# A decoder block on eight cores: the first half of each top-32 search over pairwise maxima, the scores less their maximum made on TensorE, and a new hand-out order

## The chip, the cores and the metric

The program runs on the 8 cores of one Trainium2 chip. Each core computes 4 of the 32 sequences and shares nothing with the others. The metric is the device time of the slowest core in microseconds (us), as the median of several runs. Engines are named as in the profile: PE is TensorE (PEld its weight loads), DVE is VectorE, ACT is ScalarE, POOL is GpSimd, SP is SyncE.

## The reference, cut to what matters

Each sequence has 128 tokens of 128 channels. Three stages follow each other, each with a residual and a layer norm: a gated mixer with a scan along the sequence, cross attention with 16 heads of 8 channels, and a quantised feed-forward layer of 512 hidden units. The change is in the attention:

```
scores = einsum('bhqe,bhke->bhqk', Q, K) / sqrt(E)      # 128 x 128 for each sequence and head
top_k = max(16, L // 4)                                 # 32
top_vals, top_idx = lax.top_k(scores, top_k)
sparse = full_like(scores, -inf).at[..., top_idx].set(top_vals)
A = softmax(sparse, axis=-1)
context = einsum('bhqk,bhke->bhqe', A, V)
```

So of each row of 128 scores the 32 largest are kept. The other two stages are untouched in what they compute.

## The kernel before, in words

**Units.** A core has 4 sequences x 16 heads. Two heads of a sequence (HG = 2) are a unit, so there are 32 units. Unit u passes through these steps, each of which runs on one engine:

- `scores` (PE, L1680): one f32 matmul of 128x256 into `ps_scores`; `scores_copy` (ACT, L1271) copies it into slot u mod 8 of `sc_sb`.
- `top` (DVE, `top_round`, L828): four rounds. In each, for both heads, MAX8 (L843) takes the 8 largest of what is left into `top`, and MATCH_REPLACE8 (L863, with a short MATCH_VALUE_LOAD ahead of it) overwrites them with -3e38 in `rest`. The last round has no replace. `top.n` in the order is round n mod 4 of unit n div 4. The first round signals `top8_ready`, the fourth `topk_done`.
- `gaps` (POOL, L768): the scores less the 32nd value. `turn_gaps` (PE, L1695) transposes them into `ps_rank`, `signs` (ACT, L1300) takes sign and square, `rank` (PE, L1717) counts by two bf16 matmuls how many ties stand in front, `barred` (ACT, L1308) turns that into zero for kept scores and a positive number for the others.
- `falls` (POOL, L778): the scores less the row's maximum, into `fall`. `weigh` (PE, L1705) opens `ps_probsT` with a bf16 matmul by zeros and adds the two transposed heads of `fall` by f32 matmuls against the identity. `bar_rest` (PE, L1726) adds -32768 times the barred mask, `exps` (ACT, L1323) takes the exponential, `times_v` (PE, L1750) multiplies by the values.

Unit 31 is finished in another way (`probs_last`, L990): DVE masks and scales its exponentials itself, and PE transposes them.

**Single banks.** `ps_rank` and `ps_probsT` exist once: `turn_gaps` of a unit waits for `barred` of the one before, `weigh` for `exps` of the one before. `gap`, `fall`, `signT`, `nonzeroT` and `barredT` have two buffers each.

**Order.** Every engine runs its instructions strictly in the order of the list `ORDER` (L110), a written-out list of some 820 steps. The mixer of sequence 0 comes first (mostly on DVE and ACT), then the units start. The mixers of sequence 1 and of sequences 2 and 3, the weights' quantisation and the feed-forward layers (groups: sequences 0 and 1, sequence 2, sequence 3) are strewn between the units. The last group's feed-forward layer ends the program.

**Fillers.** `warm` (`keep_busy`, L1466), `idle` (`keep_going`, L1476) and `pad` (`add_zeros`, L1482) are bf16 matmuls of 128x256 whose results nobody needs; `pad` adds zeros into `ps_probsT`. They only keep TensorE running.

**DMA.** SP issues ten loads at the start and three stores of the result; ACT issues one load. None of them is in question here.

Of the kernel before, what the change touches and what calls it, by code (L numbers as in the profile page):

```python
# [95 lines left out]
def head_masks():  # L96
# [23 lines left out]
    top.2 scores.1 conv.2 top.3 scores_copy.1 conv_sigmoid.1 top.4 gaps.0 conv_exp.2 silu.1 top.5 project_dt.1  # L120
    falls.0 scores.2 top.6 conv_cap.2 project_values.1 dt_exp.1 scores_copy.2 weigh.0 top.7 v_copy.1 dt_cap.1
    scores.3 k_copy_low.1 top.8 gaps.1 turn_gaps.0 project_gate.1 softplus.1 v_attn_copy.0 falls.1 top.9 signs.0
    rope.1 gate_exp.1 top.10 k_copy_high.1 pad.0 mixer_residual.1 rank.0 v_attn_copy.1 cum.1 scores_copy.3 vin.1
# [1810 lines left out]
```

## Time and profile before

| | |
|---|---|
| time, median of 3 runs | 137.38 us (136.01 to 137.49) |
| span of the profiled execution, slowest core | 135.6 us |
| spans of the other cores in it | 134.0 to 135.6 us |
| instructions | 3339 |

The span runs from the first to the last instruction of a core. The page states no time of its own for the profiled execution besides its span; the median of the runs is 1.8 us above the span, and that much is taken to lie around it. In the busy times an instruction counts from its start to its end, although the next one can start before that end; so the distance between two starts, read from the timeline, tells better what one costs its engine.

### The profile page before, as it was taken

How to read it: one execution, taken by the hardware profiler on the slowest of the kernel's cores; microseconds unless marked ns; L12 is line 12 of the kernel's file. 1: busy time of each engine (PE TensorE's matmuls, PEld its weight loads, DVE VectorE, ACT ScalarE, POOL GpSimd, SP SyncE). 2: the span in 40 equal slices, each digit the busy share in tenths (PEclk: the TensorE clock that was granted, in tenths of full speed). 3: DMA queues.
4: the chain of work that ended last, by engine and by line, in shares of the span. 5: the costliest groups of instructions: out<-in, count | busy, mean ns of one | idle time of the engine just before them, and what ended most of it. 6: DMA issues, size and time to landing. Idle time of an engine off the chain costs nothing.

```text
span 135.6 us, 3339 instructions; the slowest of 8 cores (134.0 to 135.6 us)
## 1 busy us (share of the span) xinstructions
PE 119.6 (88%) x847; PEld 93.2 (69%) x847; DVE 117.2 (86%) x696; ACT 110.3 (81%) x361; POOL 87.9 (65%) x180
## 2 busy tenths in 40 slices
PE   5799989989867999999689998899999888898990
PEld 3577667768654967887477876777768767767770
DVE  5439498998999999999999999999999999993342
ACT  4268988998779689888998489979898999998651
POOL 7987357897799397997896348723848584450410
PEclk9999999999999999999998699999999999999998
DMA  3892000000000000000000000000000000010001
GB/s 70 166 265 85 2 5 5 0 0 0 0 2 5 0 0 0 2 0 7 0 0 0 5 2 2 2 0 0 5 2 0 0 5 0 2 39 2 5 0 39
DMA packets 3069, 2.46 MB, mean 18 GB/s; under 512 B 229, under 2 KB 2794, under 8 KB 3050
## 3 DMA queue, kind: packets, MB, share of 16 engines
q1 hardware_dynamic: 2906, 2.18, 6.5%
q8 instruction: 7, 0.11, 0.3%
q14 instruction: 12, 0.10, 0.3%
q10 hardware_dynamic: 144, 0.07, 0.2%
HBM read 1.99 MB, written 0.26 MB: 17 GB/s over the span
## 4 chain that ended last, share of the span: by engine, by line
PE 40%; ACT 24%; POOL 15%; DVE 9%; issue 9%; ACTq 0%; POOLq 0%
PE ps_probsT L1464 12%; PE ps_rank L1464 6%; PE ps_scores L1464 6%; PE ps_ctx L1464 5%; DVE top L843 4%; DVE rest L863 3%; ACT qT L1047 3%; PE ps_rank L1702 3%; ACT barredT L1313 3%; PE ps_e L1464 3%; PE ps_d L1464 3%; ACT prT L1330 2%; POOL fall L784 2%; ACT signT L1304 2%; POOL convdiag L656 2%
## 5 line engine op out<-in xcount | busy, mean ns | idle before, releaser
L843 DVE MAX8 top<-rest 128x8 f32<-128x128 f32 x192 | 45.9, 282 | 0.0
L863 DVE MATCH_REPLACE8 rest<-top,rest 128x128 f32<-128x128 f32 x130 | 35.0, 278 | 0.0
L784 POOL TENSOR_TENSOR fall<-sc_sb,top 128x256 f32<-128x256 f32 x31 | 19.5, 631 | 8.6 <-PE ps_probsT L1464 7.2
L774 POOL TENSOR_TENSOR gap<-sc_sb,top 128x256 f32<-128x256 f32 x31 | 19.1, 616 | 5.2 <-DVE top L843 2.7
L1464 PE MATMUL ps_scores<-kmaskT,qT 128*128 128x256 f32 x62 | 20.1, 407 | 0.1
L1464 PE MATMUL ps_probsT<-ident_sb,fall 128*128 128x128 f32 x124 | 19.5, 281 | 0.0
L1313 ACT ACTIVATE barredT<-ps_rank,cst 128x256 bf16<-128x256 f32 x31 | 14.7, 474 | 3.9 <-PE ps_rank L1464 3.0
L1464 PEld LDWEIGHTS ps_probsT<-ident_sb,fall 128*128 128x128 f32 x124 | 16.9, 198 | 0.9 <-issue 0.5
L863 DVE MATCH_REPLACE8 rest<-top,sc_sb 128x128 f32<-128x128 f32 x64 | 17.2, 277 | 0.0
L1464 PEld LDWEIGHTS ps_ctx<-vaug,prT 128*128 128x128 f32 x120 | 15.4, 191 | 0.6 <-ACT prT L1330 0.2
L843 DVE MAX8 top<-sc_sb 128x8 f32<-128x128 f32 x64 | 15.1, 278 | 0.7 <-ACT sc_sb L1047 0.7
L1464 PE MATMUL ps_ctx<-vaug,prT 128*128 128x9 f32 x120 | 15.0, 244 | 0.0
L1464 PE MATMUL ps_probsT<-half,zeros 128*128 128x256 bf16 x56 | 12.4, 276 | 2.9 <-ACT prT L1330 2.1
L1330 ACT ACTIVATE prT<-ps_probsT 128x256 f32<-128x256 f32 x31 | 11.8, 380 | 3.7 <-PE ps_probsT L1464 3.5
L1306 ACT ACTIVATE nonzeroT<-signT 128x256 bf16<-128x256 bf16 x31 | 12.9, 417 | 1.0
L1702 PE MATMUL ps_rank<-ident_sb,gap 128*128 128x128 f32 x62 | 12.5, 284 | 1.3 <-ACT barredT L1313 1.2
L1047 ACT ACTIVATE sc_sb<-ps_scores 128x256 f32<-128x256 f32 x31 | 11.7, 377 | 1.6 <-PE ps_scores L1464 1.6
L1304 ACT ACTIVATE signT<-ps_rank 128x256 bf16<-128x256 f32 x31 | 11.9, 384 | 0.7 <-PE ps_rank L1702 0.7
L1464 PEld LDWEIGHTS ps_probsT<-half,zeros 128*128 128x128 bf16 x56 | 5.8, 105 | 7.4 <-issue 4.0
L1464 PEld LDWEIGHTS ps_scores<-kmaskT,qT 128*128 128x128 f32 x62 | 9.6, 195 | 1.4 <-issue 1.0
L863 DVE MATCH_VALUE_LOAD rest<-top,rest 128x8 f32 x130 | 10.3, 79 | 0.0
L1702 PEld LDWEIGHTS ps_rank<-ident_sb,gap 128*128 128x128 f32 x62 | 7.2, 145 | 3.8 <-issue 2.8
(334 smaller groups left out, 282.4 us busy)
## 6 DMA issues: line engine op xcount, KB each, us to landing
w_sb<-in_w SPq DMA_DIRECT2D x2, 256.0 KB
wts<-in_weights SPq DMA_DIRECT2D x2, 192.0 KB, 5.2
win_sb<-in_in_proj_w SPq DMA_DIRECT2D x1, 256.0 KB, 5.5
cst<-in_late SPq DMA_DIRECT2D x1, 204.5 KB, 5.5
x_sb<-in_x SPq DMA_DIRECT2D x1, 192.0 KB, 6.8
ctx_sb<-in_ctx SPq DMA_DIRECT2D x1, 192.0 KB, 7.1
out<-out_sb SPq DMA_DIRECT2D x1, 128.0 KB, 1.9
out<-out_sb SPq DMA_DIRECT2D x2, 64.0 KB, 1.6
```

Of the source, the lines that this page charges most:

```text
L656: st.done(g_.tensor_scalar(convdiag[:, j, :], ident, convw[:, j:j + 1], None, ALU.mult))
L774: g_.tensor_tensor(gap[:, u % MARKS, :, :], sc_sb[:, s, :, :], top[:, s, :, TOPK - 1:TOPK].broadcast_to([P, HG, S]), ALU.subtract)\
L784: g_.tensor_tensor(fall[:, u % MARKS, :, :], sc_sb[:, s, :, :], top[:, s, :, 0:1].broadcast_to([P, HG, S]), ALU.subtract)\
L843: ins = v.max(top[:, s, j, 8 * r:8 * r + 8], left(j))
L863: ins = v.match_replace(rest[:, u % RESTS, j, :], top[:, s, j, 8 * r:8 * r + 8], left(j), TAKEN)
L1047: return a.activation(out_, in_, ACT.Identity, bias=bias, scale=scale)
L1304: a.activation(signT[:, n, :], ps_rank[:, GAP_AT], ACT.Sign).then_inc(q["signs_made"], 1)
L1306: a.activation(nonzeroT[:, n, :], signT[:, n, :], ACT.Square).then_inc(q["nonzero_made"], 1)
L1313: a.activation(barredT[:, u % MARKS, :], ps_rank[:, RANK_AT], ACT.Relu, bias=rank_from)\
L1330: ins = a.activation(out_, in_, ACT.Exp, scale=SCALE)
L1464: return t.matmul(out_, lhsT, rhs, start=start, stop=stop)
L1702: ins = t.transpose(ps_rank[:, token(j)], gap[:, u % MARKS, j, :], ident)
```

## The change

**Pairwise split rows.** For units 1 to 30 a new buffer `split` takes the place of `rest`. `highs` and `lows` (DVE) make, from the two halves of each row of 128 scores, the 64 pairwise maxima and the 64 pairwise minima. They work on up to two units at once (units 2 and 3, 4 and 5, ...; units 1 and 30 alone), so there are 16 of each. Rounds 1 and 2 of the search run on the 64 maxima, rounds 3 and 4 on all 128 (what is left of the maxima, and the minima). Units 0 and 31 are searched as before.

**Scores less their maximum.** `falls`, its buffers and the matmul by zeros are gone. `weigh` computes the transposed scores on PE from the same keys and queries as `scores`, and adds minus the maximum by a matmul of the broadcast maximum against minus the identity. Only this second part waits for `top8_ready`.

**Fillers.** `pad` (25 matmuls) is gone, `idle` falls from 56 to 16 matmuls; `warm` keeps its counts.

**Forms.** POOL's `tensor_scalar` instructions with one operation, and two with the pairs (mult, min) and (max, add), are written with two operations as (mult, add) or (min, max) instead. One memset of POOL is gone, and one 128x128 constant (`minus`) is added.

**Order.** `ORDER` is written anew. On DVE, rounds of two neighbouring units now alternate; at the start `x_turn.0` stands further ahead of `xs.0`; the last steps of sequence 2's feed-forward layer move behind the last search.

```diff
-IDLE = (9, 12, 5, 2, 6, 1, 3, 4, 1, 3, 3, 2, 5,)
-PAD = (9, 4, 2, 2, 2, 6,)
+HALF, BATCH = S // 2, 2
+IDLE = (2,) * 8
...
-    xs.0 setup_idents.0 squares.0 rms.0 setup.0 warm.0 x_turn.0 warm.1 xs_turn.0 xn.0 conv.0 warm.2 ctx_turn.0
+    warm.0 setup_idents.0 squares.0 x_turn.0 setup.0 warm.1 rms.0 xs.0 xs_turn.0 warm.2 ctx_turn.0 warm.3 xn.0
...
+    highs.24 scores.28 top.90 barred.20 clip_x2.0 exps.19 turn_gaps.21 x2_round.0 weigh.20 top.91 signs.21 top.96
+    gaps.22 bar_rest.20 rank.21 scores_copy.28 top.100 xq_turn.0 times_v.19 barred.21 top.94 scores.29 exps.20
...
+    barred.25 out_spread.0 turn_gaps.26 top.111 on_turn.1 weigh.25 highs.28 signs.26 gaps.27 lows.28 attn_residual.1
+    top.112 oT_copy.1 rank.26 bar_rest.25 scores_copy.30 attn_out.1 barred.26 top.113 exps.25 turn_gaps.27
...
-    attn_rstd.1 bar_rest.28 times_v.27 out.0 falls.29 top.121 turn_gaps.29 exps.28 signs.29 attn_offset.1 idle.10
-    weigh.29 top.122 rank.29 x2.1 times_v.28 barred.29 top.123 clip_x2.1 top.124 neg_max.30 x2_round.1 idle.11
+    top.127 barred.30 inverse.3 bar_rest.30 sum_of_top.31 probs.31 normalise.3 on_turn.2 exps.30 oT_copy.2 x2.1
+    probs_turn.31 attn_out.2 probs_turn.32 times_v.30 exps.31 clip_x2.1 exps.32 times_v.31 x2_round.1 times_v.32
...
-                self.e.tensor_scalar(out_[:, c], in_[:, c], EXP_CEIL, None, ALU.min).then_inc(m[g].sem(ready), 1)
+                self.e.tensor_scalar(out_[:, c], in_[:, c], EXP_CEIL, 0.0, ALU.min, ALU.max).then_inc(m[g].sem(ready), 1)
...
-                    g_.tensor_scalar(hu[part_], hr[part_], MAGIC + 127.0, None, ALU.min)\
+                    g_.tensor_scalar(hu[part_], hr[part_], MAGIC + 127.0, MAGIC - 128.0, ALU.min, ALU.max)\
...
-            def falls(u):
-
-                s = u % SLOTS
-                g_.wait_ge(q["top8_ready"], u + 1)
-
-                wait(g_, q["probsT_ready"], u - MARKS + 1)
-                g_.tensor_tensor(fall[:, u % MARKS, :, :], sc_sb[:, s, :, :],
-                                 top[:, s, :, 0:1].broadcast_to([P, HG, S]), ALU.subtract)\
-                    .then_inc(q["falls_made"], 1)
...
+                if r == 0:
+                    wait(v, q["probsT_ready"], u - SLOTS + 1)
                 if r == 0 and u > 0:
-                    v.wait_ge(q["scores_copied"], u)
+                    if split_in_two(u):
+                        v.wait_ge(q["highs_made"], u // BATCH + 1)
+                    else:
+                        v.wait_ge(q["scores_copied"], u)
+                if r == ROUNDS // 2 and split_in_two(u):
+                    v.wait_ge(q["lows_made"], u // BATCH + 1)
 
                 def left(j):
-                    return rest[:, u % RESTS, j, :] if r > 0 else sc_sb[:, s, j, :]
+                    if split_in_two(u):
+                        return split[:, u % PAIRED, j, 0:HALF if r < ROUNDS // 2 else S]
+                    return rest[:, j, :] if r > 0 else sc_sb[:, s, j, :]
...
+            def halves(u, op, at, made):
+
+                which = batch(u)
+                v.wait_ge(q["scores_copied"], which[-1])
+                wait(v, q["topk_done"], which[-1] - PAIRED + 1)
+                s, p, n = u % SLOTS, u % PAIRED, len(which)
+                v.tensor_tensor(split[:, p:p + n, :, at], sc_sb[:, s:s + n, :, 0:HALF], sc_sb[:, s:s + n, :, HALF:S],
+                                op).then_inc(q[made], 1)
...
             def weigh(u):
 
-                t.wait_ge(q["falls_made"], u + 1)
...
-                mm(ps_probsT[:, 0:HG * S].rearrange("p (j s) -> p j s", j=HG), zeros[:, :],
-                   half[:, :].unsqueeze(1).broadcast_to([P, HG, S]), stop=False)
                 for j in range(HG):
-                    mm(ps_probsT[:, token(j)], fall[:, u % MARKS, j, :], ident, start=False, stop=False)
+                    mm(ps_probsT[:, token(j)], kmaskT[:, b, first + j, :], qT[:, b, quadrant, :],
+                       start=(j == 0), stop=False)
+                t.wait_ge(q["top8_ready"], u + 1)
+                for j in range(HG):
+                    mm(ps_probsT[:, token(j)], top[:, u % SLOTS, j, 0:1].broadcast_to([P, P]), minus[:, :],
+                       start=False, stop=False)
```

## Rows read from the trace of the kernel before

**Rows 1.** The page, part 1: busy time, share of the span, instructions.

```profile
PE 119.6 (88%) x847; PEld 93.2 (69%) x847; DVE 117.2 (86%) x696; ACT 110.3 (81%) x361; POOL 87.9 (65%) x180
```

**Rows 2.** Spans and granted clock of the cores.

```profile
core 0: 134.2 us, clock 1.000
...
core 5: 135.6 us, clock 0.985
core 6: 134.0 us, clock 0.999
```

**Rows 3.** Windows, core 5: PE, PEld, DVE, ACT, POOL busy, PEclk, DMA.

```profile
20.00:116.00 96.00, 87.82 (x629) 69.08 (x627) 94.66 (x597) 83.66 (x265) 69.24 (x118) 0.98 0.01 2
108.00:116.00 8.00, 6.67 (x55) 5.36 (x55) 8.00 (x53) 7.80 (x31) 5.88 (x13) 1.00 0.01 2
```

**Rows 4.** Timeline of DVE, one unit: start, length, engine, line, operation.

```profile
35.10 0.47 DVE L843 MAX8 top<-sc_sb 128x8 f32<-128x128 f32 x2
35.48 0.07 DVE L863 MATCH_VALUE_LOAD rest<-top,sc_sb 128x8 f32 x1
...
35.99 0.47 DVE L843 MAX8 top<-rest 128x8 f32<-128x128 f32 x2
...
38.20 0.47 DVE L843 MAX8 top<-sc_sb 128x8 f32<-128x128 f32 x2
```

**Rows 5.** Groups by line and shape, DVE: the costliest.

```profile
L843 DVE MAX8 top<-rest 128x8 f32<-128x128 f32 x192 | 45.9, 282 | 0.0
```

**Rows 6.** Groups by line and shape, DVE: one operation at two widths.

```profile
L984 DVE TENSOR_SCALAR hu<-ps_scores 128x512 f32<-128x512 f32 x1 | 0.7, 691 | 1.3 <-PE ps_scores L1464 1.3
...
L882 DVE TENSOR_SCALAR xnp<-ps_rank 128x128 f32<-128x128 f32 x1 | 0.3, 292 | 1.0 <-PE ps_rank L1498 1.0
```

**Rows 7.** Timeline, first unit of the mixer: two-input operations of DVE, one of POOL.

```profile
10.40 0.28 DVE L903 TENSOR_TENSOR ra<-ps_b,cst 128x128 f32<-128x128 f32 x1
10.60 0.28 DVE L904 TENSOR_TENSOR rb<-ps_b,cst 128x128 f32<-128x128 f32 x1
...
11.65 0.56 DVE L546 TENSOR_TENSOR step_sum<-cc 128x124 f32<-128x124 f32 x1
...
11.61 0.46 POOL L533 TENSOR_TENSOR vin<-vrot,dt_ 128x128 f32<-128x128 f32 x1
```

**Rows 8.** Groups by line and shape, POOL: the costliest.

```profile
L784 POOL TENSOR_TENSOR fall<-sc_sb,top 128x256 f32<-128x256 f32 x31 | 19.5, 631 | 8.6 <-PE ps_probsT L1464 7.2 <-DVE top L843 1.2
L774 POOL TENSOR_TENSOR gap<-sc_sb,top 128x256 f32<-128x256 f32 x31 | 19.1, 616 | 5.2 <-DVE top L843 2.7 <-PE ps_rank L1702 2.3
L748 POOL TENSOR_SCALAR hu<-hr 128x512 f32<-128x512 f32 x3 | 4.4, 1489 | 4.8 <-ACT hr L1047 4.8
```

**Rows 9.** Timeline of PE: one unit between two copies.

```profile
98.42 0.27 PE L1464 MATMUL ps_probsT<-half,zeros 128*128 128x256 bf16 x1
98.53 0.61 PE L1464 MATMUL ps_probsT<-ident_sb,fall 128*128 128x128 f32 x4
98.97 0.27 PE L1464 MATMUL ps_rank<-signT,by_sign 128*128 128x256 bf16 x1
```

**Rows 10.** Timeline of DVE and PE, the first 6 us.

```profile
4.23 0.35 DVE L874 SCALAR_TENSOR_TENSOR xs<-x_sb,rms,vec 128x128 f32<-128x128 f32 x1 [1.18 <-ACT rms L1080]
...
4.37 0.77 PE L1464 MATMUL ps_c<-ident,x_sb 128*128 128x128 f32 x2 [1.43 <-POOLq L635]
...
5.14 0.42 PE L1498 MATMUL ps_rank<-ident_sb,xs 128*128 128x128 f32 x1
```

**Rows 11.** Windows of core 5, columns as in rows 3: around the clock's fall.

```profile
64.00:68.00 4.00, 2.80 (x22) 1.94 (x21) 4.00 (x28) 3.94 (x16) 3.64 (x5) 1.00 0.00 0
...
72.00:76.00 4.00, 3.92 (x21) 3.14 (x20) 4.00 (x27) 2.62 (x8) 2.20 (x5) 0.68 0.00 0
```

**Rows 12.** Timeline of DVE, core 5: the end.

```profile
123.35 0.49 DVE L998 SCALAR_TENSOR_TENSOR masked<-rest,ex 128x128 f32<-128x128 f32 x2 [1.43 <-ACT ex L1319]
...
133.24 0.41 DVE L966 TENSOR_SCALAR out_sb<-ps_d,mv,rs 128x128 f32<-128x128 f32 x1 [0.60 <-ACT rs L1080]
```

More of the change, by code:

```diff
@@ L120 @@
[L120 to L123, printed above, removed]
-    barred.0 pad.1 scores.4 top.11 conv_sigmoid.2 cap_cum.1 bar_rest.0 top.12 ctx_turn.2 decay.1 exps.0
@@ new lines @@
+    weigh.0 dt_cap.1 scores_copy.3 rope.1 top.7 v_attn_copy.0 softplus.1 highs.2 scores.4 conv_sigmoid.2
+    project_gate.1 cum.1 turn_gaps.0 top.8 scores_copy.4 vin.1 signs.0 top.9 scores.5 cap_cum.1 rank.0 decay.1
+    gate_exp.1 lows.2 k_copy_low.1 gaps.1 mixer_residual.1 chunk_cum.1 top.12 scores_copy.5 silu.2 barred.0 top.10
+    scores.6 decays.1 chunk_decay.1 turn_gaps.1 project_dt.2 highs.4 gate_cap.1 chunk_exps.1 scores_copy.6 state.1
+    gate_sigmoid.1 scores.7 top.16 seed.1 bar_rest.0 signs.1 carry_cum.1 top.13 rank.1 carry.1 v_attn_copy.1 exps.0
@@ new lines @@
+    top.11 k_copy_high.1 top.14 mix.1 gaps.2 weigh.1 mx_copy.1 barred.1 top.20 gated.1 dt_exp.2 bar_rest.1
+    project_out.1 scores_copy.7 top.15 turn_gaps.2 exps.1 top.17 mixer_sum.1 weigh.2 signs.2 mixer_mean.1 highs.6
+    gaps.3 lows.4 mixer_spread.1 rank.2 dt_cap.2 ctx_turn.2 times_v.0 top.24 mixer_rstd.1 times_v.1 barred.2 top.28
+    mixer_offset.1 quantise_w1.0 ctxT_copy.2 bar_rest.2 turn_gaps.3 x1.1 top.18 project_kv.2 signs.3 x1_turn.1
+    idle.0 top.29 rank.3 x1T_copy.1 v_attn_copy.2 top.21 project_q.1 exps.2 barred.3 weigh.3 top.19 q_copy.1 lows.6
@@ new lines @@
+    top.47 rank.9 gaps.10 scores_copy.15 highs.12 project_out.2 gaps.11 barred.9 highs.14 top.48 mixer_sum.2
+    turn_gaps.10 times_v.6 signs.10 top.52 times_v.7 mixer_mean.2 quantise_bias.0 rank.10 top.53 mixer_spread.2
+    fold.0 top.49 barred.10 exps.8 idle.3 lows.12 mixer_rstd.2 turn_gaps.11 weigh.9 lows.14 signs.11 mixer_offset.2
+    top.56 rank.11 x1.2 top.50 bar_rest.9 exps.9 x1_turn.2 ctx_copy.0 top.51 weigh.10 barred.11 top.60 x1T_copy.2
+    gaps.12 inverse.0 bar_rest.10 top.61 residual.1 turn_gaps.12 project_q.2 exps.10 residual.2 top.57 signs.12
@@ new lines @@
+    bar_rest.17 gaps.18 on_turn.0 hidden_bias.0 idle.4 top.79 scores.25 oT_copy.0 turn_gaps.18 lows.20 exps.17
+    gaps.19 attn_out.0 scores_copy.25 top.81 times_v.16 signs.18 highs.22 times_v.17 attn_sum.0 top.82 rank.18
+    idle.5 scores.26 barred.18 attn_mean.0 top.88 attn_spread.0 turn_gaps.19 weigh.18 top.83 signs.19 top.92 gaps.20
+    bar_rest.18 rank.19 attn_rstd.0 top.93 exps.18 attn_offset.0 barred.19 top.86 scores_copy.26 turn_gaps.20
+    times_v.18 signs.20 top.89 scores.27 weigh.19 top.87 scores_copy.27 lows.22 x2.0 gaps.21 bar_rest.19 rank.20
@@ L812, in run @@
                     gaps(n)
-                elif step == "falls" and n < UNITS - 1:
-                    falls(n)
             masks()
@@ L862, in top_round @@
                         st.wait(found[j])
[L863 removed]
+                    ins = v.match_replace(after(j), top[:, s, j, 8 * r:8 * r + 8], left(j), TAKEN)
                     if r == ROUNDS - 1 and j == HG - 1:
```

191 lines of the change are left out of this document (90 added, 101 removed).

## The prediction, made before the changed kernel ran

> **What bounds the kernel now.** I read the page's busy shares first. PE, DVE and ACT are all above 80% [rows 1], so no share alone names the bound. The windows do: between 20 and 116 us DVE is busy 94.66 of 96 us and ACT 83.66 [rows 3]. DVE's timeline shows why. A unit's search takes from 35.10 to 38.20, that is 3.10 us, and the next begins at once; within it two MAX8 start 0.38 us before what follows, so one costs its engine 0.19 us, though its own duration is 282 ns [rows 4, 5]. 32 units at 3.10 are 99 us of a span of 135.6. Ahead of them lies the mixer of sequence 0 (17 us), behind them a tail of some 12 us.
>
> But DVE is not alone. On core 5 its last step waits 1.43 us for ACT's `ex` [rows 12], and this core's span is 135.6 us, while core 6, of higher mean clock, ends at 134.0 [rows 2]. On core 5 the granted clock fell from 2.4 to 1.2 GHz for part of 72 to 76 us (mean 0.68), some microseconds behind a stretch in which PE was busy only 2.80 of 4 us [rows 11]. So the chain behind the search (POOL, PE, ACT: the "back end") runs almost level with DVE; near the end ACT is busy 7.80 of 8 us [rows 3]. Whatever makes DVE faster pays only while the back end keeps up.
>
> **Halved rounds.** In units 1 to 30 two of four rounds run on 64 elements in place of 128. Each has two MAX8 and two MATCH_REPLACE8: 8 x 30 = 240 instructions, each 64 elements shorter. No row shows these at 64. Their price lies between no saving (all of it fixed) and half of the 0.19 us, 0.095 each: 0 to 22.8 us. The nearest row for a slope is one DVE operation at two widths: 691 ns at 512, 292 at 128, so 1.04 ns an element [rows 6]. 64 x 1.04 = 67 ns, times 240 = **-16.0 us**. It lies between the ends, and I take it; for the range 55 to 75 ns, -13 to -18. MATCH_VALUE_LOAD stays. The shorter instruction uncovers waits: a replace needs the maxima of its own head. With 0.19 - 0.067 = 0.125 us a MAX8, the pair takes 0.25 us and the first one's result is there after 0.282 - 0.067 = 0.215 us. It just fits, so nothing is added.
>
> **Highs and lows.** 16 of each. 28 of them cover 256 elements (two units), 4 cover 128. The nearest row: two two-input operations of 128 elements start 0.20 us apart [rows 7]. With 128 more elements at 1.04 ns it is 0.33 us. 28 x 0.33 + 4 x 0.20 = **+10.0 us**. The ends are 28 x 0.20 + 4 x 0.20 = 6.4 (width free) and 28 x 0.40 + 0.8 = 12.0 (nothing fixed).
>
> The Trainium skill, page "VectorE: DVE Perf Modes", section on the TRN2 errata, gives an fp32 `tensor_tensor` (N+151)/0.96 ns, and its section on the DRAIN says that the next operation does not issue until the pipe is empty. By that, an estimate from the page, the 32 operations would cost 28 x 0.42 + 4 x 0.29 = 13.0 us and the kernel 3.0 us more than I say; the trace's two starts 0.20 us apart, with durations of 0.28 us [rows 7], speak against the second rule.
>
> **Collisions with POOL.** `step_sum` (two SBUF inputs, 124 elements) took 0.56 us, twice the 0.28 of `rb`, and it ended 0.14 us after POOL's `vin`, which ran from 11.61 to 12.07 [rows 7]. So DVE stood until POOL's instruction was over, then ran its elements. `rb` has an input in PSUM, and so shows nothing of this; MAX8 has one input, and 192 of them average 282 ns beside a busy POOL [rows 5]. `highs` and `lows` are of the exposed kind. Ends: no wait at all, or each waits out a whole `gap`: 32 x 0.616 = 19.7 us [rows 8]. In between, from the busy shares: POOL is busy 69.24 of 96 us [rows 3], less 19.5 for `falls` [rows 8]. `gap` fills 19.1 of 96 us, a chance of 0.20 of meeting one, with half of 0.616 to wait: 0.06 us. The rest of POOL's work is 30.6 us, and I estimate 23 once the forms below are shorter: 0.24 x 0.2 us = 0.05. So 0.11 us x 32 = **+3.5 us**.
>
> The Trainium skill, page "SBUF — State Buffer", Terms, calls this an exclusive lock on a port pair that is held for a full instruction, against a DVE operation with two SBUF inputs while GpSimd reads SBUF; the trace agrees in `step_sum`.
>
> **Head.** `xs` ends at 4.58, but PE turns it only at 5.14, since `x_turn` waited 1.43 us for POOL's identities and started at 4.37 [rows 10]. In the new order `x_turn` stands well ahead of `xs` and both identities use the shorter form. Between 0 and 0.56 us; I take **-0.5 us**. Loads are not moved.
>
> **PE.** Per unit the zeros (0.11 us from start to start) go, and two more f32 matmuls come. The pair of `fall` took from 98.53 to 98.97, 0.44 us [rows 9]; keys by queries at the same width has the same number of passes. 31 x (0.44 - 0.11) = +10.2 us; 25 pads and 40 idles at 0.11 go: -7.2. Net +3.0 us on PE, which stood idle 8.2 of 96 us [rows 3]: taken at nothing. If that cover is gone it costs 3.0 us.
>
> **POOL.** It loses 19.5 us of `falls`, and its 7.2 us of waits for PE [rows 8]. `hu` took 1489 ns at 512 elements [rows 8] in the form that is given up. I expect under half. POOL isn't on DVE's path, so this is worth nothing directly; it shortens the back end (`weigh` no longer waits for POOL) and the collisions. The added wait, of `top` on `probsT_ready` eight units back, stands behind weights long done: nothing. `highs` waits for two score copies in place of one; the copies run ahead in eight slots: nothing.
>
> **ACT.** Nothing removed. At the 97% of 108 to 116 us its 83.66 us would fit into 86, ten fewer than the 96 they have [rows 3]; the search asks for 2.5 fewer. Steps of sequence 2's feed-forward move behind the search, where DVE's tail takes some 12 us. I take them as hidden; if they are late, up to 1.5 us.
>
> **Sum.** -16.0 + 10.0 + 3.5 - 0.5 = -3.0 us. Against the profiled span: 132.6 us. With the 1.8 us around it, which also leads from the span to the median: **134.4 us**.
>
> **Rivals.**
> - *Few collisions, and the lag gone.* If `highs` and `lows` mostly start right behind a fourth round, before POOL's gap (14 of the 32 do so by the order), the 3.5 fall to about 1. If the looser back end also takes away the 1.43 us of wait on the slowest core [rows 12]: 134.4 - 2.5 - 1.4 = 130.5 us. For it: `falls` and POOL's slow forms go. Against: the back end has more f32 work on PE.
> - *The back end becomes the bound.* Each unit's marks go through one bank (turn, signs, square, rank, barred), ACT and PE run strictly in order, and core 5 already ended with ACT late. Then DVE's 2.5 us show up as waits for ACT and PE: 137 us.
> - *Slower: POOL's lock.* Mechanism: the `gap` released by a fourth round is queued when a pair such as `highs.24` behind `lows.22` issues, and holds up the second. The sum has 6.5 us left before collisions, so from 6.5/32 = 0.20 us of mean wait on the kernel is slower; at half a gap on top of a queue, 0.35 each, it is 137.4 - 6.5 + 11.2 = 142.1 us.
> - *Slower: the clock.* 65 fillers go. A stretch with PE busy 2.80 of 4 us went ahead of the fall on core 5, and it cost 1.4 us (135.6 against core 6's 134.0, less 0.2 of other difference) [rows 2, 11]. Three more such falls on one core: 138.6 us. Against: the fillers' time is more than replaced by real matmuls.
> - *It doesn't do what it says.* If MAX8 and replace don't get shorter with the row, +13 us: 150 us.
>
> **How the numbers follow.** Two percentages decide the verdict: about 1% (1.4 us) is what a measurement of this kernel tells from no change. The forecast's own case (132.6 to 136.0) has 0.48. The better case has 0.22, the back end 0.17, the lock 0.07, the clock 0.03, the fixed cost 0.03. Faster by over 1% (below 136.0): 0.48 + 0.22 + 0.02 of the back end's case = 0.72. Within 1%: the back end's other 0.15. Slower: 0.13. The range reaches from the better case to where the back end takes everything and its late tail a little: 130.4 to 138.0.
>
> **What would show it.** Right: MAX8 at 64 elements near 215 ns, rounds 1 and 2 at about 0.64 us; 32 two-input operations, those of 256 elements starting the next within 0.33 us or, where a `gap` runs, up to 0.6 later; the search from its first MAX8 to its last shorter by some 2.5 us; PE turning `xs` by 4.7 us. Wrong: gaps on DVE that end with ACT's score copies or PE (the back end), a `highs` group with a mean far above 0.6 us (the lock), or stretches of halved clock that are more than one on a core.

## The result, and the profile of the changed kernel

The changed kernel takes 138.24 us (median of 20 runs, 137.06 to 140.9), the kernel before 137.10 (20 runs beside it). Ratios, and the medians over cores below, are of each kernel's faster runs, those within 1.5% of its fastest and with the two halves of the chip level (18 of the 20 here, only 4 of the 14 of e14). The ratio is 1.0088, 95% interval 1.0063 to 1.0113: slower by just under 1%. The forecast was 134.4, with a range up to 138.0. It missed by 3.8 us and on the wrong side.

The profiled execution of the changed kernel took 137.06 us. Page, part 1 and the chain of part 4 (core 4, the slowest):

```profile
PE 122.0 (90%) x875; PEld 100.0 (74%) x875; DVE 114.9 (85%) x728; ACT 110.5 (82%) x361; POOL 61.4 (45%) x149
...
PE 55%; ACT 21%; issue 10%; POOL 6%; DMA 3%; DVE 2%; SPq 1%; ACTq 0%; POOLq 0%
```

Beside [rows 1], DVE lost 2.3 us, POOL 26.5, and PE gained 2.4. DVE has 2% of the chain. Groups of the changed kernel by line and shape:

```profile
L853 DVE MAX8 top<-split 128x8 f32<-128x64 f32 x120 | 20.7, 216 | 0.0
...
L873 DVE MATCH_REPLACE8 split<-top,split 128x64 f32<-128x64 f32 x120 | 24.2, 210 | 0.0
...
L886 DVE TENSOR_TENSOR split<-sc_sb 128x256 f32<-128x256 f32 x28 | 12.7, 483 | 0.6 <-ACT sc_sb L1072 0.6
...
L784 POOL TENSOR_TENSOR gap<-sc_sb,top 128x256 f32<-128x256 f32 x31 | 20.7, 672 | 17.4 <-DVE top L853 16.4 <-ACT gate L1080 0.8
...
L758 POOL TENSOR_SCALAR hu<-hr 128x512 f32<-128x512 f32 x3 | 1.8, 614 | 5.0 <-ACT hr L1072 4.9
```

So the pieces came out as forecast: 216 ns for a MAX8 at 64 elements (215 forecast), a quarter off MATCH_REPLACE8's 279 (210), `hu` at 614 ns against 1489 [rows 8]. What a pairwise operation costs its engine is read from starts, in DVE's timeline of the changed kernel, core 4:

```profile
59.80 0.83 DVE L886 TENSOR_TENSOR split<-sc_sb 128x256 f32<-128x256 f32 x1
60.56 0.34 DVE L853 MAX8 top<-split 128x8 f32<-128x64 f32 x2
...
63.15 0.76 DVE L886 TENSOR_TENSOR split<-sc_sb 128x256 f32<-128x256 f32 x2
63.82 0.35 DVE L853 MAX8 top<-split 128x8 f32<-128x64 f32 x2
```

Two of them take 0.67 us, 0.33 each, as forecast; one takes 0.76. Over all 28 the mean from start to start is 0.40. And yet the end stands. What happened to the search is in the same engine's timeline near its end, on core 7, the fastest, and in ACT's beside it:

```profile
114.78 0.48 DVE L853 MAX8 top<-split 128x8 f32<-128x128 f32 x2
117.86 0.49 DVE L853 MAX8 top<-sc_sb 128x8 f32<-128x128 f32 x2 [2.61 <-ACT sc_sb L1072]
...
117.38 0.38 ACT L1072 ACTIVATE sc_sb<-ps_scores 128x256 f32<-128x256 f32 x1
```

DVE was early at its last search and stood 2.6 us for ACT's `scores_copy.31`; it does on every core. It looks like a misplaced copy. The chain, followed back from the last instruction, says otherwise. By line, 92 to 118 us: core 6 before, then core 7 after:

```profile
by line: DVE rest L863 33.2%; DVE top L843 32.7%; issue 13.8%; POOL gap L774 7.0%; POOL fall L784 4.6%; PE ps_ctx L1464 3.1%; PE ps_probsT L1464 2.5%; PE ps_rank L1702 1.7%; POOL nmean L728 0.9%; PE ps_rank L1464 0.8%; POOL nb L734 0.3%; PO
```

```profile
by line: PE ps_probsT L1488 38.6%; PE ps_rank L1720 13.2%; PE ps_ctx L1488 13.0%; PE ps_scores L1488 7.8%; PE ps_rank L1488 7.8%; ACT barredT L1337 7.0%; PE ps_d L1488 4.2%; issue 3.3%; PE ps_b L1488 1.7%; ACT sc_sb L1072 1.4%; PE ps_e L148
```

On this core two thirds of the stretch belonged to the search before; afterwards nearly nine tenths belong to PE, one matmul released by the matmul before it. But core 6 is a core that kept its clock. The page of the kernel before is of core 5, and its part 4, which the prediction did not use, says:

```profile
PE 40%; ACT 24%; POOL 15%; DVE 9%; issue 9%; ACTq 0%; POOLq 0%
```

On that core nothing of the chain from 92 to 118 us is DVE's. And on core 6 nothing is between 20 and 64 us:

```profile
by line: PE ps_probsT L1464 13.1%; PE ps_ctx L1464 9.2%; issue 9.0%; PE ps_scores L1464 8.1%; POOL fall L784 5.3%; PE ps_d L1464 5.3%; ACT qT L1047 4.9%; PE ps_rank L1464 4.2%; PE ps_rank L1702 3.9%; POOL gap L774 3.0%; PE ps_e L1464 2.7%;
```

So the search set the time of before only from some 64 us on, and up to the end of it only on cores that kept their clock; elsewhere mostly PE, POOL and ACT (the back end) did already. In pieces (start, length, what; core 7 after):

```profile
100.88 1.00 PE ps_probsT L1488 x9
101.88 0.22 PE ps_rank L1488 x2
102.10 0.65 PE ps_d L1488 x4
102.75 0.06 issue
102.81 0.41 PE ps_rank L1720 x2
103.22 1.00 PE ps_probsT L1488 x9
```

The 1.00 us of `ps_probsT` is one unit: four matmuls of scores (0.44 from start to start), four of the maximum by -I (0.45), one of the bar. Before it was 0.11 + 0.44 + 0.11.

### The profile page after: what moved, and what is told of

It is laid out like the page before. It is cut to its first block, busy times and chain, and to the rows that moved or that the text cites. A ratio compares the mean times of both kernels' runs of the same rounds, so it can differ in the third digit from the quotient of the medians.

```text
span 135.3 us, 3420 instructions; the slowest of 8 cores (134.4 to 135.3 us)
## 1 busy us (share of the span) xinstructions
PE 122.0 (90%) x875; PEld 100.0 (74%) x875; DVE 114.9 (85%) x728; ACT 110.5 (82%) x361; POOL 61.4 (45%) x149
## 4 chain that ended last, share of the span: by engine, by line
PE 55%; ACT 21%; issue 10%; POOL 6%; DMA 3%; DVE 2%; SPq 1%; ACTq 0%; POOLq 0%
PE ps_probsT L1488 16%; PE ps_scores L1488 9%; PE ps_ctx L1488 7%; PE ps_rank L1488 7%; PE ps_rank L1720 6%; ACT barredT L1337 4%; PE ps_d L1488 4%; DMA wts<-in_weights 3%; PE ps_b L1488 3%; PE ps_e L1488 3%; ACT qT L1072 2%; ACT kmaskT L1072 2%; ACT signT L1328 1%; ACT sc_sb L1072 1%; PE ps_c L1488 1%
## 5 line engine op out<-in xcount | busy, mean ns | idle before, releaser
L853 DVE MAX8 top<-split 128x8 f32<-128x64 f32 (+1 forms) x240 | 48.2, 250 | 0.2 <-DVE split L873 0.2
L873 DVE MATCH_REPLACE8 split<-top,split 128x64 f32<-128x64 f32 (+1 forms) x180 | 40.4, 233 | 0.0
L1488 PE MATMUL ps_probsT<-qT,kmaskT 128*128 128x128 f32 x124 | 19.6, 280 | 0.4 <-ACT prT L1354 0.3
L1488 PE MATMUL ps_probsT<-minus,top 128*128 128x128 f32 x124 | 18.9, 275 | 0.0
L1488 PEld LDWEIGHTS ps_probsT<-qT,kmaskT 128*128 128x128 f32 x124 | 16.7, 191 | 1.5 <-ACT prT L1354 1.0
L1488 PEld LDWEIGHTS ps_probsT<-minus,top 128*128 128x128 f32 x124 | 16.3, 192 | 0.0
L873 DVE MATCH_VALUE_LOAD split<-top,split 128x8 f32 x180 | 14.7, 82 | 0.0
L886 DVE TENSOR_TENSOR split<-sc_sb 128x256 f32<-128x256 f32 (+1 forms) x32 | 13.7, 458 | 1.0 <-ACT sc_sb L1072 1.0
L1488 PE MATMUL ps_d<-half 128*128 128x256 bf16 x39 | 8.4, 356 | 1.1 <-POOL half L615 1.1
L1488 PE MATMUL ps_rank<-nonzeroT,by_nonzero 128*128 128x256 bf16 x31 | 8.5, 274 | 0.5 <-ACT nonzeroT L1330 0.5
```

The costliest lines, as they stand in the source:

```text
L853: ins = v.max(top[:, s, j, 8 * r:8 * r + 8], left(j))
L873: ins = v.match_replace(after(j), top[:, s, j, 8 * r:8 * r + 8], left(j), TAKEN)
L886: v.tensor_tensor(split[:, p:p + n, :, at], sc_sb[:, s:s + n, :, 0:HALF], sc_sb[:, s:s + n, :, HALF:S], op).then_inc(q[made], 1)
L1488: return t.matmul(out_, lhsT, rhs, start=start, stop=stop)
```

## Where the microseconds are, on cores that kept their clock

The last marks are ACT's `barredT` of unit 30. Core 6 before, core 7 after, units 29 and 30:

```profile
117.60 0.47 ACT L1313 ACTIVATE barredT<-ps_rank,cst 128x256 bf16<-128x256 f32 x1
...
122.03 0.46 ACT L1313 ACTIVATE barredT<-ps_rank,cst 128x256 bf16<-128x256 f32 x1
```

```profile
117.65 0.48 ACT L1337 ACTIVATE barredT<-ps_rank,cst 128x256 bf16<-128x256 f32 x1
...
120.59 0.46 ACT L1337 ACTIVATE barredT<-ps_rank,cst 128x256 bf16<-128x256 f32 x1
...
131.60 0.41 DVE L991 TENSOR_SCALAR out_sb<-ps_d,mv,rs 128x128 f32<-128x128 f32 x1 [0.79 <-ACT rs L1105]
```

Unit 30's marks are 1.4 us earlier; the last `out_sb` is where it was (131.63 on core 6 before). By these marks the tail is 1.4 us longer. But unit 29's marks are level, and from them to the last `out_sb` both kernels need 14.0 us: the order of before put unit 30's marks 4.4 us behind unit 29's, the new one 2.9. So the whole lead that was forecast, 3.0 us, is missing by unit 29, and how much of it is booked on the tail depends on the mark that is taken. The stores come on top: before, a first `out` left at 130.70, now both leave from 131.94 on, and the span is 134.4 against 134.0 [rows 2]. In the tail DVE and POOL of core 7 show where the lead of unit 30's marks goes:

```profile
126.36 0.61 DVE L1001 TENSOR_SCALAR q<-q 128x128 f32<-128x128 f32 x1
128.66 0.69 DVE L1009 TENSOR_SCALAR hu<-ps_scores 128x512 f32<-128x512 f32 x1 [1.68 <-PE ps_scores L1488]
...
126.28 0.61 POOL L758 TENSOR_SCALAR hu<-hr 128x512 f32<-128x512 f32 x1 [2.59 <-ACT hr L1072]
```

The second group's feed-forward (`hu` of POOL, `ffn_residual.1` of PE, a whole norm of ACT) now lies in the last one's path. Ahead of that, POOL's `on`, which lies on the chain in both kernels, starts at 121.48 in place of 120.40 and takes 0.71 us in place of 0.35. The clip of `q` took 0.61 us beside POOL's `hu`, 0.23 before; `hidden.2`, the last group's first feed-forward product, starts 1.20 us behind the transposition of `q` (core 7) where it started 0.74 behind it (core 6 before); the last `out_sb` waits 0.79 for ACT in place of 0.60.

The rest is in the spread over the cores. From the lists of spans and clocks, medians over the runs, for falls the mean (a "fall" is a core whose mean granted clock was under 0.991; dips to 0.993 to 0.998, which only the versions with the old order show, are not counted: on core 1 of before, 0.995, the dip lies behind 128 us, and the core is no further behind at its last `out_sb` than at its first MAX8):

| kernel | fastest core | slowest core | falls a run | ratio to before |
|---|---|---|---|---|
| before | 133.9 | 135.5 | 1.2 | 1 |
| changed | 134.3 | 136.5 | 3.2 | 1.0088 (1.0063 to 1.0113) |
| e1 copy 31 early | 134.6 | 136.8 | 2.8 | 1.0118 (1.0072 to 1.0164) |
| e2 full rows | 133.9 | 135.6 | 1.6 | 1.0010 (0.998 to 1.0039) |
| e3 falls on POOL | 138.2 | 140.2 | 7.5 | 1.0373 (1.0316 to 1.043) |
| e4 before, halved | 136.6 | 137.4 | 0.2 | 1.0173 (1.0115 to 1.023) |
| e5 before, scores twice | 141.6 | 142.7 | 0 | 1.0586 (1.053 to 1.0642) |
| e6 search 14 us shorter | 133.3 | 135.3 | 1.8 | 0.9978 (0.9954 to 1.0002) |
| e7 no maximum on PE | 133.1 | 137.6 | 4.0 | 1.0144 (1.011 to 1.0178) |
| e8 tail fillers | 134.3 | 136.1 | 0.5 | 1.0049 (1.0018 to 1.008) |
| e9 head and tail | 134.4 | 135.1 | 0 | 0.9996 (0.9972 to 1.0021) |
| e10 = e9, maximum in unit 30 only | 133.4 | 135.1 | 1.7 | 0.9968 (0.9939 to 0.9997) |
| e11 = e9, full rows | 133.9 | 134.8 | 0 | 0.9947 (0.9923 to 0.9972) |
| e13 = e11, tail reordered | 134.2 | 135.2 | 0 | 0.9999 (0.997 to 1.0028) |
| e14 = e13 and e10's edit | 134.6 | 135.9 | 2.2 | 1.0057 (1.0012 to 1.0101) |
| e15 = e9, pair 14 later | 134.2 | 135.0 | 0 | 0.9998 (0.9968 to 1.0027) |

## Experiments: is it the copy, the search, or the back end?

Theory 1 below is that the copy is misplaced, theory 2 that the back end is level with the search or bounds, theory 3 that cores lose their clock.

**e1, the copy moved.** The suspect that the trace names first.

```diff
+move(("scores", 31), ("rank", 27))
+move(("scores_copy", 31), ("exps", 26))
```

> The changed kernel with one edit: PE's scores.31 and ACT's scores_copy.31 stand as far ahead of top.124 in the written order as in the kernel before. Theory 1 (placement): the 2.6 us for which DVE waited for this copy before its last search go, nothing else takes their place, and the kernel is 2.0 to 2.6 us faster than the changed one: 0.990 to 0.994 of the kernel before. Theory 2 (the back end is level with the search): DVE's last round ends 2 us earlier, but DVE's last step then waits for ACT's ex or prT, and the end moves by less than 0.7 us: 1.004 to 1.009 of before. Theory 3 (clock): the slowest core is the one that lost its clock in a stretch; the wait goes and some core still shows 0.975 to 0.987, so about half of the gain is seen, 0.995 to 1.003.

1.0118, and the fastest core at 134.6, 0.3 later than in the changed kernel; no theory had it so slow, and theory 2 is nearest. Its profiled execution ran PE at half pace from end to end (span 227 us), so the next lines are from another execution of the same kernel, e12.

> A second look at e1_copy31_early, whose one profiled execution ran PE at half pace from end to end and can't be read. Theory 2 (the back end is level): DVE has no 2.6 us of wait for scores_copy.31, its last MAX8 of the search ends 2 us earlier than in the changed kernel, its step masked then waits 2 us or more for ACT's ex, and exps.29 stands at 119.8 to 120.3 as in both kernels.

DVE's timeline, core 4 of e12 (138.62 us):

```profile
118.12 0.48 DVE L861 MAX8 top<-rest 128x8 f32<-128x128 f32 x2
...
121.51 0.49 DVE L1031 SCALAR_TENSOR_TENSOR masked<-rest,ex 128x128 f32<-128x128 f32 x2 [2.40 <-ACT ex L1351]
```

The wait of 2.6 us is gone, the search ends 2.5 us earlier than on core 7 of the changed kernel, and DVE's next step stands 2.40 us for ACT's `ex`. The wait has moved from one place to another and the end has not come earlier, so the copy's place does not bound. Theory 1 falls.

**e6, a search 14 us shorter.**

```diff
-                        return split[:, u % PAIRED, j, 0:HALF if r < ROUNDS // 2 else S]
+                        return split[:, u % PAIRED, j, 0:HALF]
...
-                     "top": top_round, "highs": highs, "lows": lows}
+                     "top": top_round, "highs": highs}
```

> The changed kernel with all four rounds of a split unit on the 64 pairwise maxima, and the lows left out, so that a pair's second value is never found (the kept set differs); the last copy of the scores early. DVE has about 120 x 67 ns = 8 us and 6 us of lows less, 14 us in all. If the search bounded, the kernel would be 8 us or more faster: 0.94 of before or below. Theory P or A (the back end bounds): within 1 us of the changed kernel, 1.00 to 1.013 of before, and DVE gets 10 us and more of waits for ACT's score copies and for topk buffers.

DVE is busy 98.5 us in place of 114.9, and that brings the fastest core 1.0 us (134.3 to 133.3). DVE's waits, core 4, 16 to 122 us (total, times, longest):

```profile
DVE split L892 <- ACT sc_sb L1078: 13.0, 9, 4.1
DVE masked L1029 <- ACT ex L1349: 3.7, 1, 3.7
```

Nearly all of it turned into waits. This is the plainest answer: in the changed kernel the search does not bound.

**e2, full rows again.** `split_in_two` returns False, `rest` gets four buffers, and `highs` and `lows` go.

> The changed kernel with all four rounds on 128 elements again, and no pairwise maxima and minima; the order of the rest unchanged. DVE has 240 x 67 ns = 16 us more and 12 us less, so 4 us more. Theory 1 (placement, search bounds up to unit 30): the search ends about 4 us later, the wait of 2.6 us for scores_copy.31 closes up, so the end is 1.4 to 2 us later than in the changed kernel: 1.02 of before. Theory 2 (back end bounds): DVE's waits shrink and the time is that of the changed kernel within 0.7 us: 1.005 to 1.013 of before.

Neither: 1.0010, 0.8% faster than the changed kernel, though DVE has 2.7 us more to do (117.6 busy us). Theory 1's 1.02 is out, and theory 2 did not have it faster.

**e4, halved rounds alone, on the kernel before.**

> The kernel before with the halved rounds alone (highs and lows one after the other ahead of the first round of a pair of units; POOL's falls, PE's zeros, pads and idles, POOL's forms, and the rest of the order as before). Theory 1 (the forecast's sum holds where nothing is displaced): 16.0 less 12.0 less some collisions, 2 to 3 us faster: 0.978 to 0.985 of before. Theory 2 (the back end, with POOL's falls still in it, is level with the search): DVE gets waits for score copies or for ex, and the time is within 0.7 us of before: 0.995 to 1.005. Collisions with POOL (falls and gaps, 39 us of 96): a mean of highs and lows above 0.6 us would make it slower than before.

2.7 us slower on the fastest core and no better on any. The pairwise operations average 469 and 321 ns, below the 0.6 us that the expectation set for collisions with POOL, so these do not explain it. DVE waits 4.5 us for score copies (one of them 2.9) and PE 1.6 us for POOL's queue: a pair's `highs` need the second copy a unit early, and the order of before does not have it then. Part of this is my placing of the steps, so the run does not price halving as such.

**e5, the second product alone, on the kernel before.**

```diff
-                mm(ps_probsT[:, 0:HG * S]..., zeros[:, :], half[:, :]..., stop=False)
-                for j in range(HG):
-                    mm(ps_probsT[:, token(j)], fall[:, u % MARKS, j, :], ident, start=False, stop=False)
+                for j in range(HG):
+                    mm(ps_probsT[:, token(j)], kmaskT[:, b, first + j, :], qT[:, b, quadrant, :], ...)
+                for j in range(HG):
+                    mm(ps_probsT[:, token(j)], top[:, u % SLOTS, j, 0:1].broadcast_to([P, P]), minus[:, :], ...)
```

> The kernel before with the second product on PE in place of POOL's falls, the zeros and their turn; rows, pads, idles and the rest of the order as before. PE has 31 x 0.33 = 10.2 us more, and nothing is taken out for it. Theory 1 (search bounds; PE's 8.2 us of idle time between 20 and 116 take it nearly all): within 0.7 us of before, 0.995 to 1.005. Theory 2 (PE is level): PE runs late and the kernel is 2 us or more slower, 1.015 to 1.03. Theory 2b: the back end loses its wait for POOL, so where the last step waited for ex the kernel is up to 1.4 us faster, 0.990.

7.7 us slower, for 10.2 us more on PE: the largest effect in this study. PE's idle time of 8.2 us [rows 3] hid a quarter of it. That is nearly twice the most that theory 2 had (1.03, 4 us): what was idle time of PE was mostly not there to be filled. Nearly all of it is lost by unit 29's marks, 125.05 on core 5 against 117.60.

**e7, the other way: PE relieved.** The loop over the maximum by -I is left out.

> The changed kernel without the two products of the row maximum by -I in each unit's weigh: the exponentials are taken of scores without their maximum subtracted. PE has 31 x 0.22 = 6.8 us less, nothing else changes. Theory P: cores without a lost clock end 2.5 to 5 us earlier than 134.3, 0.97 to 0.99 of before; DVE's search shows no new waits and bounds next. Theory A (ACT bounds, PE has slack): within 0.7 us of the changed kernel.

The fastest core gains 1.2 us (133.1), not 2.5 to 5. (The expectation counts half of what is left out: the four matmuls of a unit take 0.45 us from start to start, 14 us in all.) With the same first MAX8, 16.73 us, unit 30's marks come at 118.93 on core 5 against 120.59 on core 7 of the changed kernel, 1.7 us earlier. The chain of core 1, 92 to 118 us, says why:

```profile
by line: issue 12.6%; ACT signT L1328 11.9%; ACT barredT L1337 8.6%; ACT nonzeroT L1330 8.4%; PE ps_ctx L1488 7.9%; PE ps_rank L1720 6.5%; PE ps_scores L1488 6.2%; ACT prT L1354 5.8%; PE ps_rank L1488 5.3%; PE ps_d L1488 4.8%; ACT junk L109
```

ACT takes over, with 53% of this stretch. So PE bounds the changed kernel, but ACT stands only 1.2 to 1.7 us behind: 14 us off PE bring no more. As a whole the kernel was 1.0144, slower than either theory had it: four cores a run fell, one profiled core to a mean clock of 0.938, and the slowest core decides.

**e3, the difference back on POOL in the changed kernel.**

> The changed kernel with POOL's falls, PE's zeros and their turn again in place of the second product (and the last copy of the scores early, as in e1_copy31_early). PE has 31 x 0.33 = 10.2 us less, POOL 19.5 us more. Theory P (PE's stream bounds the changed kernel, since it is level with the search): the cores without a lost clock end 2 to 4 us earlier than the 134.3 of the changed kernel, 130.5 to 132.5, and the kernel is 0.975 to 0.99 of before. Theory A (ACT and the marks' ring bound, PE has slack): within 0.7 us of the changed kernel, 1.005 to 1.013. Theory L (POOL's lock on the pairwise operations, with 39 us of POOL's two-input work beside them): highs and lows average above 0.6 us and the kernel is at 1.015 or above, as e4_before_halved was.

138.2 on the fastest core. Theories P and A are out. Theory L's time is met (1.015 or above), but not its condition. POOL's waits on core 1, 20 to 122 us:

```profile
POOL fall L806 <- PE ps_probsT L1513: 21.6, 20, 2.2
POOL gap L796 <- DVE top L877: 3.8, 5, 1.2
```

With two buffers, a `fall` placed early waits for PE two units back, and holds up every `gap` queued behind it on POOL; PE then waits 6.0 us for `gap`. `highs` and `lows` average 468 ns and not above 0.6 us, so theory L is out too, and 7.5 of 8 cores a run fall. It does not price PE's relief, and only shows what one queued wait does.

## Experiments: the clock in head and tail

In e2's profiled execution core 3 fell and core 1 did not, with the same start of the search (16.77 and 16.79 us). Windows (columns as in [rows 3]), core 3, then core 1:

```profile
124.00:128.00 4.00, 2.73 (x19) 1.40 (x18) 1.73 (x5) 2.42 (x6) 0.61 (x1) 0.91 0.00 0
128.00:132.00 4.00, 4.00 (x25) 2.94 (x24) 1.60 (x4) 1.45 (x7) 0.26 (x2) 0.50 0.02 4
```

```profile
124.00:128.00 4.00, 2.74 (x24) 1.64 (x22) 1.72 (x5) 2.42 (x6) 0.61 (x1) 1.00 0.00 0
128.00:132.00 4.00, 3.52 (x36) 2.92 (x34) 2.01 (x5) 2.06 (x9) 0.41 (x2) 1.00 0.02 4
```

PE has the same work on both, thin between 124 and 128 us; one core is then granted 1.2 GHz in place of 2.4 (0.50) and ends at 135.9 instead of 133.9. The changed kernel has the same 2.73 or 2.74 us there on all its cores. Before, PE was busy all of 124 to 128.

**e8, fillers there.**

```diff
-IDLE = (2,) * 8
+IDLE = (2,) * 6 + (7, 7)
```

> The changed kernel with 14 fillers in place of 4 in the stretch of 124 to 128 us, where PE is busy 2.74 of 4 us on every core (behind hidden.1, ahead of the third x2 turn). Theory 3 (the clock falls that make the changed kernel's slowest core 136.5 against 134.3 lie in the tail, behind this stretch): no core shows 0.987 or 0.975 any more in most runs, the slowest core is at 134.5 to 135.5, and the kernel is 0.992 to 1.002 of before. If the falls have another place: 1.005 to 1.013 as the changed kernel, or up to 0.5 us more for the fillers.

Falls go from 3.2 a run to 0.5, the ratio from 1.0088 to 1.0049 (the two intervals overlap; the expectation's own two ranges lie on either side). So most falls were in the tail. But cores of full granted clock still end anywhere from 134.3 to 136.5 (before: 133.9 to 134.6). That spread is in the head: on all eight cores of the changed kernel's profile the last `out_sb` starts 114.8 to 114.9 us behind the first MAX8, and the first MAX8 itself starts anywhere from 16.73 to 17.65. PE of the changed kernel, core 4, then core 7:

```profile
6.45 0.80 PE L1488 MATMUL ps_scores<-center,wts 128*128 128x128 f32 x2 [0.42 <-DMA wts<-in_weights]
...
8.11 1.49 PE L1488 MATMUL ps_d<-half 128*128 128x256 bf16 x6
```

```profile
5.79 0.64 PE L1488 MATMUL ps_scores<-center,wts 128*128 128x128 f32 x2
...
7.82 0.82 PE L1488 MATMUL ps_d<-half 128*128 128x256 bf16 x6
```

The same six fillers take 1.49 us on one and 0.82 on the other: core 4 still runs at half pace, and its first MAX8 is at 17.65 against 16.73. In the new head PE reaches the product of these weights at 5.79 us, where it came to it at 6.49 before (core 5, no wait), and on four of the eight cores they have not landed: these wait 0.34 to 0.69 us. But cores 3 and 5 do not wait and still spend 1.49 us on the six fillers. The head of [rows 10] is earlier by 0.63 us, and this is what follows it.

**e9, both.**

```diff
-WARM = (8, 1, 2, 2, 3, 6, 7, 5, 3, 2, 3, 18, 3, 9,)
-IDLE = (2,) * 8
+WARM = (8, 1, 2, 5, 1, 6, 7, 5, 3, 2, 3, 18, 3, 9,)
+IDLE = (2,) * 6 + (7, 7)
```

> The changed kernel with two edits of fillers: the 14 in the tail of e8_tail_fillers, and in the head three fillers moved from behind wqc.0 to ahead of it (5 and 1 in place of 2 and 3), so that PE is busy while it waits for the weights. Theory 3, now in two parts: a core on which these weights land late has PE idle 0.42 to 0.74 us near 6.0 us and runs its matmuls at half pace up to 9.4 or later, which costs it 0.9 us; a core that falls in the tail loses 2 us. With both covered, most cores end at 134.3 (the changed kernel's undisturbed ones) and the slowest at 134.6 to 135.3: 0.992 to 1.000 of before. If the head's part is another cause, full-clock cores stay at 134.3 to 136 as in e8_tail_fillers, 1.002 to 1.008.

Not one fall in 12 runs of 8 cores, slowest core 135.1, 0.9996. Theory 3 holds for the tail. For the head it holds by half: only one core of the eight still waits for `wts` (0.21 us, core 4), yet three spend 1.34 to 1.49 us on the six fillers, and the first MAX8 still starts anywhere from 16.73 to 17.56. So the slowest core gained, and the weights are not the only thing that decides when PE comes to full pace.

**e10, e11.** On top of e9: the maximum by -I in unit 30 alone (`HG if u >= FOLDED else 0`, more fillers); or full rows.

> e9_head_and_tail with the product of the maximum by -I in unit 30 alone, where the logarithm of the sum needs it; in units 0 to 29 the exponentials are taken of the scores themselves and the division by the sum makes it good (the guard against overflow is left out). PE has 30 x 0.45 = 13 us less by start to start (6.8 of product per 31 units by pairs), and 22 more fillers stand in the order against the stretches in which it then idles. Theory: PE level with ACT. As e7_no_minus, whose undisturbed cores ended at 133.1, ACT takes PE's place on the chain (13.9 of 26 us between 92 and 118): cores at 132.9 to 133.5, and with the falls covered the slowest at 133.5 to 134.5: 0.983 to 0.993 of before. If the fillers don't hold the clock: 1.0 to 1.015.

> e2_full_rows (no halved rounds, no highs and lows) with the fillers of e9_head_and_tail. Its undisturbed cores ended at 133.9 against the 134.3 with halved rounds. If halving is worth nothing while PE bounds: within 0.5 us of e9_head_and_tail, 0.990 to 0.998. If the halved rounds give slack that the covered kernel can use: 1 us or more slower than e9_head_and_tail.

e10: 133.4 as forecast for the fastest core, but 1.7 cores a run fall (in the profiled execution core 3, between 68 and 76 us), 0.9968, short of its 0.983 to 0.993. e11, which keeps the exact computation and drops the halving, is the fastest version here: 0.9947, 136.5 us, ahead of both kernels by little but clear of noise. Beside e9 (136.9), as e2 beside the changed kernel, halved rows are worth less than nothing in this order. The kernel before was not tried with more fillers, so no run says how much of this it would gain too.

**e15, why halving costs.** `barredT` of e9 and e11 run level to unit 11 (63.8 and 63.9 us) and part at unit 12 (69.7 and 69.1). POOL's `gap.12` of e9, then e11:

```profile
65.00 0.61 POOL L784 TENSOR_TENSOR gap<-sc_sb,top 128x256 f32<-128x256 f32 x1 [2.75 <-DVE top L853]
```

```profile
64.17 0.62 POOL L784 TENSOR_TENSOR gap<-sc_sb,top 128x256 f32<-128x256 f32 x1 [1.83 <-DVE top L850]
```

In the halved kernel DVE makes the halves of pairs 12 and 14 before it ends unit 12.

```diff
+for step in (("highs", 14), ("lows", 14), ("top", 56)):
+    ORDER.remove(step)
...
+ORDER[at:at + 3] = [("highs", 14), ("lows", 14), ("top", 56)]
```

> e9_head_and_tail with highs.14, lows.14 and top.56 behind unit 12's last round (top.51) instead of ahead of it: 0.4 + 0.4 + 0.65 us of DVE's work leave the way of gap.12. The halved kernel and the full-rows kernel run level up to unit 11 (barred.11 at 63.8 and 63.9) and part at unit 12 (69.7 and 69.1), where PE and ACT stand for POOL's gap.12 (65.0 and 64.2). Theory S (the halves' cost comes ahead of a unit that the chain waits for, their saving after it): barred.12 comes 0.6 to 1.2 us earlier, the lead lasts to barred.30, and the kernel is 0.4 to 1.0 us faster than e9_head_and_tail: 0.992 to 0.997. Rival: another wait (project_q.2, scores.16) holds unit 13, and the lead is gone by unit 15: within 0.2 us of e9_head_and_tail.

`gap.12` starts at 63.57 and `barredT.12` at 69.0, as theory S has it; by unit 15 it is 77.5 against e9's 77.6 and e11's 77.1. The rival holds: the lead was gone, and the ratio is e9's. The place of the first loss is shown, the price of halving as a whole is not: something between units 13 and 15 holds it again.

**e13, e14: two that failed.**

```diff
+move(("hidden_bias", 2), ("idle", 7))
+move(("ffn_residual", 1), ("ffn_residual", 2))
```

> e11_full_rows_covered with two steps of PE's tail placed otherwise: sequence 2's hidden_bias ahead of the last idle, and the second group's ffn_residual behind hidden.2. From the last units' marks (barred.30, 120.6 in the changed kernel, 122.3 in the kernel before) to the last out_sb (131.6 in both) the changed kernel takes 1.7 us longer. Theory T (the second group's feed-forward, which now lies in the tail, stands in the last group's way): between the turn of the last q and hidden.2 PE has 0.4 us of ffn_residual.1 and 0.2 to 0.3 of hidden_bias.2 in the changed kernel; with both out of the way hidden.2 starts 0.5 us earlier behind the turn, and the kernel is 0.4 to 0.6 us faster than e11_full_rows_covered: 0.990 to 0.992 of before. Rival: the last group waits for ACT's xqT copy in any case, and nothing moves: 0.993 to 0.996.

`hidden.2` starts 0.25 us earlier, and the end 0.3 us later: 0.9999, slower than either side of the expectation. DVE's last step, core 4:

```profile
131.41 0.41 DVE L996 TENSOR_SCALAR out_sb<-ps_d,mv,rs 128x128 f32<-128x128 f32 x1 [1.36 <-ACT rs L1110]
```

It waits 1.36 us for ACT, which has the other group's norm ahead of it in its order. So taking PE's steps out of the way does not shorten the tail; ACT's order holds it. (The 1.7 us in the expectation is by core 0 of before; by core 6, as above, it is 1.4.)

> e13_tail_reordered with the product of the maximum in unit 30 alone (as e10_maximum_last_unit; the guard against overflow is left out) and 24 + 8 more fillers, eight of them behind project_q.2, where a core of e10_maximum_last_unit lost its clock (68 to 76 us). PE's work and DVE's are then both near level. If PE's work is what the end hangs on: 0.8 to 1.2 us faster than e13_tail_reordered, 0.982 to 0.986. If DVE's full rows (4 us more than halved) take PE's place: within 0.4 us of e13_tail_reordered. If a core still loses its clock in most runs: 0.2 us or more slower than e13_tail_reordered.

1.0057, and the last branch of the expectation is what came: 2.2 cores a run fall all the same. Its marks of unit 29 are 0.5 us earlier than e13's (116.6 and 117.1), those of unit 30 only 0.1, and the fastest core ends 0.4 later. The product and two sets of fillers (22 and 8) changed at once, so the run does not say whether full rows take PE's place.

## Why the prediction was wrong

- **Halved rounds** (-16.0): right, 216 ns for 215.
- **Highs and lows** (+10.0): right, 0.33 us where nothing is in the way. With 0.40 in the mean, 28 x 0.40 + 4 x 0.20 = 12.0, so **the collisions** cost 2.0 us and not 3.5. The Trainium skill, page "VectorE: DVE Perf Modes", section on the TRN2 errata, has (N+151)/0.96 ns, 0.42 us for 256 elements. The trace agrees as to the duration of one (0.41 us for a free one at 256, 0.28 at 128) and disagrees as to its cost by starts (0.33 and 0.20).
- **The search's sum**: -2.5 without the head, measured -2.3 (first MAX8 to the end of unit 30's: 100.8 and 98.5 us). Right, and worth nothing.
- **PE, "net +3.0 us, taken at nothing".** This is the step that failed, together with its premise in the first paragraph, that the search bounds the kernel before. The premise was read from busy shares; the chain of that page gives DVE 9%. The term set PE's idle total of 8.2 us against new work, but idle time is where PE stood for something. e5 puts the second product at 7.7 us where nothing is taken out for it. In the changed kernel 65 fillers go in exchange, and still PE has nearly nine tenths of the chain from 92 to 118 us where, on cores that kept their clock, the search had two thirds. Unit 29's marks came no earlier, unit 30's 1.4 us earlier, instead of 3.0. The rival *the back end becomes the bound* (0.17) is what happened; it had the mechanism, and its 137 us lacked the tail and the clock.
- **Sequence 2's feed-forward in the tail, "hidden, up to 1.5 if late"**: it was late, 1.4 us by unit 30's marks and nothing by unit 29's, so its price is not settled; the stores lost another 0.4. I called it hidden without asking whose queue it stood in.
- **Clock** (rival, 0.03): priced by three falls on one core. It came as more cores that fall, 3.2 for 1.2 a run; and the slowest of eight decides. Slowest less fastest core went from 1.6 to 2.2 us.
- **Head** (-0.5): `xs` is turned at 4.51, as said. Kept on core 7 and lost again on core 4, where the wait for weights and PE's half pace took 0.9 (first MAX8 at 17.65 against 16.73).

The miss adds up: 3.0 (the lead, gone by unit 29's marks; by unit 30's 1.6 there and 1.4 in the tail) + 0.4 (stores) + 0.6 (spread over the cores, by head and clock) = 4.0, against 136.5 - 132.6 = 3.9 us by the slowest core.

Open: what holds units 13 to 15 in the halved kernel, and what apart from `wts` delays PE's full pace in the head. No run takes out the 65 fillers alone, so what they gave back beside the second product is argued and not shown; if they stood where PE waited anyway, the exchange was never net 3.0 us.

## What to carry to other kernels

Read the chain of the page before the busy shares: an engine can be busy 86% of the span and have 9% of the chain. When two engines are both near 90%, work taken from one and given to the other is not free because the other "stands idle 8 us": price the move by putting it alone into the kernel (e5), and ask how far the next engine is behind by shortening the bounding one a lot (e6). A wait that appears on the relieved engine is no cause until moving its releaser moves the end (e1 did not). With eight cores the time is that of the unluckiest: compare fastest cores (or cores with the same start of the search) for the mechanism, slowest for the time, and keep fillers wherever a reorder leaves PE thin.

## What the runs showed of the hardware that was not expected

- The same program at the same work falls on some cores and not on others: in e2, 2.73 and 2.74 us of PE in 124 to 128 us, core 3 granted 0.50 afterwards, core 1 1.00; in the changed kernel ten more fillers cut this from 3.2 cores a run to 0.5.
- A full granted clock does not mean full pace in the head: six fillers in 1.49 us on a core whose clock reads 1.00, in 0.82 on another.
- One execution of e1 ran all of PE at half pace (f32 matmuls of 128 columns start 0.22 us apart where they start 0.11 apart, and last 443 ns where they take 280) with a granted clock of 1.000 on seven cores, span 227 us.
